# Graph attention, experts, neighbour mean, experts: expert rows stored in (node, choice) order and loaded back whole, weights on ScalarE, norms in six groups, small loads moved

### What is the reference?

```python
edge_index = jnp.stack([src, dst])
x = x + _L0_gnn_ref(_layernorm(x), src, dst, ...)  # two graph attention layers over the edges, 8 heads
x = x + _L0_ffn_ref(_layernorm(x)[None], ...)[0]   # a shared expert, and the sum over the best 2 of 8 of weight * expert
x = x + _L1_gnn_ref(_layernorm(x), ..., edge_index)  # x @ W1.T + b1 + mean of neighbours @ W2.T + b2
x = x + _L1_ffn_ref(_layernorm(x)[None], ...)[0]
return x

def _L1_ffn_ref(x, gate_w, gate_b, w1, b1, w2, b2, gamma, beta):
    topk_vals, topk_idx = jax.lax.top_k(x @ gate_w + gate_b, 2)
    topk_w = softmax(topk_vals)
    h = relu(einsum('bsh,ehf->bsef', x, w1) + b1)
    expert_out = einsum('bsef,efh->bseh', h, w2) + b2
    moe = sum(topk_w[..., None] * take_along_axis(expert_out, topk_idx), axis=2)
    y = x + moe
    return (y - mean(y)) / sqrt(var(y) + EPS) * gamma + beta
```

### Which lines change?

Each expert tile is scattered by GpSimd, seven tiles behind its gather, into a DRAM tensor ordered by choice and node; rows without a node go to spare rows. Each node tile then gets its two expert rows with one plain load from SyncE (six buffers), ScalarE multiplies both by their weights, GpSimd adds them to each other, and VectorE adds the sum to the node rows. Statistics, roots and norms after an expert stage go in six groups of 6, 6, 5, 4, 3 and 1 tiles. The last stage has 20 row buffers in place of 4, and its stores go 18 tiles behind its loads. At the start the first destinations are loaded ahead of the other lists, x comes in thirds after the weights, the second part of the item lists is made inside the feature loop (locals_vector, locals_tensor, keys_sync: the former code of items_vector, items_tensor and items_sync), each lane's keys come in one load instead of three, and the table rows have 6 buffers instead of 3. Expert tiles have 4 output buffers instead of 2. Two memsets of the mean go from VectorE to GpSimd.

```diff
+    FB = 6
+    PICKS, OUTS, BEHIND, YS, NR = 6, 4, 7, 20, 4
+    GROUPS = [range(0, 6), range(6, 12), range(12, 17), range(17, 21), range(21, 24), range(24, NT)]
+    NGR = len(GROUPS)
+    HOOK = 2
...
     def items_scalar(a):
+        with nc.allow_non_contiguous_dma(reason="the first dst of each edge tile"):
+            a.dma_start(first_i, dr["dst"][0:(ET - 1) * P + 1:P].unsqueeze(0)).then_inc(firsts_landed, 16)
...
     def items_sync(q):
-        half = (NT - 1) // 2
-        for a, b in ((0, half), (half, NT - 1)):
+        third = ceil_div(NT - 1, 3)
+        q.wait_ge(firsts_landed, 16)
+        weights_sync(q, 0)
+        for i in range(3):
+            a, b = i * third, min(NT - 1, (i + 1) * third)
             q.dma_start(x[:, a:b, :],
-                        dr["x"][a * P:b * P, :].rearrange("(t p) d -> p t d", p=P)).then_inc(x_landed, 16)
+                        dr["x"][a * P:b * P, :].rearrange("(t p) d -> p t d", p=P)).then_inc(x_landed[i], 16)
         q.wait_ge(pads, 1)
-        q.dma_start(x[0:LAST, NT - 1, :], dr["x"][(NT - 1) * P:N, :]).then_inc(x_landed, 16)
-        weights_sync(q, 0)
-        q.wait_ge(items_ready, NODE_TILES)
-        with nc.allow_non_contiguous_dma(reason="one word per item"):
-            q.dma_start(item_tile.rearrange("(c p) -> p c", p=P), node_tile_i).then_inc(item_row_landed, 16)
-        q.wait_ge(item_row_landed, 16)
-        q.dma_start(item_tile_row, item_tile[0:NI].unsqueeze(0)).then_inc(item_row_landed, 16)
+        q.dma_start(x[0:LAST, NT - 1, :], dr["x"][(NT - 1) * P:N, :]).then_inc(x_landed[2], 16)
...
     def gat_sync(q, layer):
-        if layer == 0:
-            q.wait_ge(items_ready, ITEMS)
-            q.wait_ge(stream_written, 16 * (NIC + 2))
-        lane_loads = lanes_sync(q) if layer == 0 else iter(())
+        lane_loads = iter(())
         for j in range(NT):
+            if layer == 0 and j == HOOK - 1:
+                keys_sync(q)
+                lane_loads = lanes_sync(q)
             n = rows_of(j)
             q.wait_ge(feat_kept, 2 * (layer * NT + j) + 1)
-            q.dma_start(tables[layer][j * P:j * P + n, :], feats[0:n, j % 3, :]).then_inc(table_landed[j % 3], 16)
-            next(lane_loads, None)
-            next(lane_loads, None)
+            q.dma_start(tables[layer][j * P:j * P + n, :], feats[0:n, j % FB, :]).then_inc(table_landed[j % FB], 16)
+            if j > HOOK:
+                next(lane_loads, None)
...
     def gat_vector(v, layer):
         for j in range(NT + 1):
+            if layer == 0 and j == HOOK:
+                locals_vector(v)
...
-        for i in range(NTILES[layer]):
-            q.wait_ge(tout_ready, qi(layer, i))
-            q.dma_start(expert_rows[layer][i * P:(i + 1) * P, :], m.tout[:, i % 2, :]).then_inc(tile_out_landed[i % 2], 16)
+
+    def pairs_sync(q, layer, j):
+
+        m, n = spaces[layer], rows_of(j)
+        if j == 0:
+            for i in range(NTILES[layer] - OUTS, NTILES[layer]):
+                wait_tile_out(q, layer, i)
+        if j >= PICKS:
+            q.wait_ge(pair_added, layer * NT + j - PICKS + 1)
+        rows = pair_rows[layer][1:SPARE_ROWS, :].rearrange("(k t p) d -> t p k d", k=2, p=P)
+        q.dma_start(m.picked[0:n, j % PICKS, :, :], rows[j, 0:n, :, :]).then_inc(picked_landed[j % PICKS], 16)
...
-        for q in range(NTILES[layer] + 3):
+        for q in range(NTILES[layer] + BEHIND):
...
+            if q >= BEHIND:
+                i = q - BEHIND
+                g.wait_ge(tout_ready, qi(layer, i))
+                g.indirect_dma_start(
+                    out=pair_rows[layer],
+                    out_offset=bass.IndirectOffsetOnAxis(ap=m.slot_place[:, i:i + 1], axis=0),
+                    in_=m.touts[i % OUTS], in_offset=None,
+                ).then_inc(tile_out_landed[i % OUTS], 16)
+            if layer == 0 and 4 <= q < NTILES[0] + 3:
...
-        g.wait_ge(second_psum, qi(layer, NTILES[layer] - 1))
-        for q in range(2):
-            g.wait_ge(tile_out_landed[q], tile_out_from[q] + 16 * tile_count(layer, NTILES[layer] - 2 + q, 2))
-        for i in range(NT + 1):
-            if i < NT:
-                if i >= 4:
-                    g.wait_ge(pair_added, 2 * (layer * NT + i - 3))
-                for k in range(2):
-                    at = k * NT + i
-                    g.indirect_dma_start(
-                        out=m.picked[:, i % 4, k, :], out_offset=None, in_=expert_rows[layer],
-                        in_offset=bass.IndirectOffsetOnAxis(ap=m.pair_at[:, at:at + 1], axis=0),
-                    ).then_inc(picked_landed[i % 4], 16)
-            if layer == 1 and i >= 3:
-                gamma_gpsimd(g, i - 3)
+        if layer == 0:
+            g.memset(sums, 0.0).then_inc(ring_ones, 1)
+            g.memset(g_ring[:, :, D:D + 2], 1.0).then_inc(ring_ones, 1)
+        for n, nodes in enumerate(GROUPS):
+            for j in nodes:
+                pairs_gpsimd(g, layer, j)
+            if layer == 1 and n:
+                for j in GROUPS[n - 1]:
+                    gamma_gpsimd(g, j)
         if layer == 1:
-            for j in range(NT - 2, NT):
+            for j in GROUPS[-1]:
                 gamma_gpsimd(g, j)
+
+    def pairs_gpsimd(g, layer, j):
+        rows = spaces[layer].picked[:, j % PICKS, :, :]
+        g.wait_ge(pair_scaled, layer * NT + j + 1)
+        g.tensor_tensor(rows[:, 0, :], rows[:, 0, :], rows[:, 1, :], ALU.add).then_inc(pair_summed, 1)
...
+    def pairs_scalar(a, layer):
+
+        m = spaces[layer]
+        first = 2 if layer == 0 else 3 + NGR
+        done = 0
+        for j in range(NT + 1):
+            if j < NT:
+                wait_picked(a, layer, j)
+                rows = m.picked[:, j % PICKS, :, :]
+                for k in range(2):
+                    o = a.activation(rows[:, k, :], rows[:, k, :], ACT.Copy, scale=m.pair_w[:, k, j:j + 1])
+                o.then_inc(pair_scaled, 1)
+            while done < NGR and (j > GROUPS[done][-1] or j == NT):
+                part = rstd[:, GROUPS[done][0]:GROUPS[done][-1] + 1]
+                a.wait_ge(var_ready, first + done + 1)
+                a.activation(part, part, ACT.Sqrt).then_inc(root_ready, 1)
+                done += 1
...
-        if layer == 0:
-            v.wait_ge(x_shared, NT)
-            for j in range(NT):
-                v.wait_ge(picked_landed[j % 4], picked_landed_from[j % 4] + 32 * slot_count(0, j, 4))
-                v.scalar_tensor_tensor(x[:, j, :], m.picked[:, j % 4, 0, :], m.pair_w[:, 0, j:j + 1], x[:, j, :],
-                                       ALU.mult, ALU.add).then_inc(pair_added, 1)
-                v.wait_ge(pair_added, 2 * j + 1)
-                v.scalar_tensor_tensor(x[:, j, :], m.picked[:, j % 4, 1, :], m.pair_w[:, 1, j:j + 1], x[:, j, :],
-                                       ALU.mult, ALU.add).then_inc(pair_added, 1)
-        else:
+        if layer == 1:
             last_vector(v)
...
     def mean_sync(q):
-        q.wait_ge(pair_added, 2 * NT)
+        q.wait_ge(second_psum, qi(0, NTILES[0] - 1))
         sorted_back_sync(q)
         for n, name in ((0, "L1_gnn_W1"), (1, "L1_gnn_W2")):
             q.dma_start(wa[:, n, :, :], dr[name].rearrange("(o p) i -> p o i", p=P)).then_inc(mean_w_landed, 16)
         for n, name in ((0, "L1_gnn_b1"), (1, "L1_gnn_b2")):
             q.dma_start(b12[:, n, :], dr[name].partition_broadcast(P)).then_inc(mean_w_landed, 16)
+        for i in range(NT + 2 * PICKS):
+            if i < NT:
+                pairs_sync(q, 0, i)
+            if i >= 2 * PICKS:
+                j = i - 2 * PICKS
+                n = rows_of(j)
+                q.wait_ge(norm_row, j + 1)
+                q.dma_start(norm_table[j * P:j * P + n, :], n_rows[0:n, j % NR, :]).then_inc(norm_landed[j % 4], 16)
         for n, name in ((0, "L1_ffn_gamma"), (1, "L1_ffn_beta")):
-            q.dma_start(gamma_beta[:, n, :], dr[name].partition_broadcast(P)).then_inc(mean_w_landed, 16)
-        for j in range(NT):
-            n = rows_of(j)
-            q.wait_ge(norm_row, j + 1)
-            q.dma_start(norm_table[j * P:j * P + n, :], n_rows[0:n, j % 4, :]).then_inc(norm_landed[j % 4], 16)
+            q.dma_start(gamma_beta[:, n, :], dr[name].partition_broadcast(P)).then_inc(shared_landed, 16)
...
+    def group_stats(v, layer, n, row):
+
+        m, nodes = spaces[layer], GROUPS[n]
+        for j in list(nodes) + [None]:
+            if j is not None:
+                if layer == 1:
+                    v.wait_ge(y_landed[j % 4], y_value(j))
+                v.wait_ge(pair_summed, layer * NT + j + 1)
+                v.tensor_tensor(row(j), row(j), m.picked[:, j % PICKS, 0, :], ALU.add).then_inc(pair_added, 1)
+            i = nodes[-1] if j is None else j - 1
+            if i >= nodes[0]:
+                v.wait_ge(pair_added, layer * NT + i + 1)
+                vo(v.bn_stats(stats[:, i, :], row(i)))
+        vo.wait()
+        for j in nodes:
```

(177 more changed lines are left out.)

110 lines of the change are left out of this document (47 added, 63 removed).

### Where does the old version spend its time?

How to read it: one execution, slowest core, us unless ns; L and a number is a source line. 1 busy time by engine, 2 the same in 40 slices (tenths; PEclk the granted TensorE clock), 3 DMA queues, 4 the chain that set the end, 5 groups by cost and what they waited for, 6 DMA issues and landing times.

```text
span 3176.5 us, 39840 instructions
## 1 busy us (share of the span) xinstructions
PE 2159.2 (68%) x10661; PEld 1739.0 (55%) x10662; DVE 1768.4 (56%) x4215; ACT 1059.0 (33%) x2852; POOL 1939.4 (61%) x1926
## 2 busy tenths in 40 slices
PE   2477767765877777369999999315555556449970
PEld 1255545544555555268889999314343335449960
DVE  4678987883777777924122222255554445614437
ACT  0287556644566666222233333100000001113320
POOL 1477767724777777777776664437777773025337
PEclk9678887776677777669999999659997777569995
DMA  3455455524555555140311111253333333142224
GB/s 84 119 133 134 125 123 135 136 79 120 130 134 135 133 135 134 28 167 1 107 36 38 38 38 34 72 197 113 103 103 103 104 103 63 49 129 72 71 77 135
DMA packets 221542, 315.34 MB, mean 99 GB/s; under 512 B 73552, under 2 KB 167631, under 8 KB 221039
## 3 DMA queue, kind: packets, MB, share of 16 engines
q0 software_dynamic: 83088, 196.26, 23.6%
q1 hardware_dynamic: 137778, 116.14, 12.4%
q10 hardware_dynamic: 460, 0.40, 0.0%
HBM read 276.75 MB, written 36.29 MB: 99 GB/s over the span
## 4 chain that ended last, share of the span: by engine, by line
PE 32%; POOL 13%; issue 4%; DMA 4%; DVE 4%; SPq 2%; ACT 0%; DVEq 0%; another core or an unknown queue 0%; POOLq 0%; ACTq 0%
PE bank L1635 10%; POOL arena L1989 10%; PE bank L1724 10%; PE bank L1677 3%; POOL arena L1509 3%; PE bank L1692 3%; PE bank L2048 2%; DMA arena<-norm_table,arena 2%; PE bank L1656 1%; PE bank L1610 1%; PE bank L1712 1%; PE bank L2015 1%; PE bank L1601 1%; SPq L1469 1%; SPq L1450 1%
## 5 line engine op out<-in xcount | busy, mean ns | idle before, releaser
L651 POOL DMA_INDIRECT arena<-table,arena x830 | 804.9, 970 | 367.4 <-issue 232.4
L787 PE MATMUL bank<-arena 128*128 128x264 f32 x1660 | 616.7, 520 | 184.6 <-DVE arena L983 118.2
L787 PEld LDWEIGHTS bank<-arena 128*128 128x128 f32 x1660 | 387.1, 252 | 297.3 <-DVE arena L958 85.9
L1989 POOL DMA_INDIRECT arena<-norm_table,arena x415 | 403.2, 972 | 171.1 <-issue 119.4
L1261 POOL DMA_INDIRECT sorted_places<-edge_value,edge_place x391 | 396.6, 1014 | 121.2 <-issue 121.2
L1492 POOL DMA_INDIRECT arena<-token_rows,arena x120 | 165.3, 1377 | 385.7 <-PE bank L1712 229.8
L2048 PE MATMUL bank<-arena 128*128 128x258 f32 x830 | 268.3, 479 | 184.8 <-DMA arena<-norm_table,arena 176.5
L1635 PE MATMUL bank<-arena 128*128 128x128 f32 x2816 | 337.6, 277 | 0.2 <-DVE arena L1923 0.2
L1568 ACT ACTIVATE arena<-bank,arena 128x128 f32<-128x128 f32 x704 | 200.6, 368 | 392.9 <-PE bank L1635 392.9
L983 DVE TENSOR_TENSOR arena<-arena,bank 128x264 f32 x830 | 313.6, 423 | 31.1 <-PE bank L787 26.9
L2048 PEld LDWEIGHTS bank<-arena 128*128 128x128 f32 x830 | 185.3, 234 | 261.1 <-DMA arena<-norm_table,arena 219.4
(11 more groups left out here) (303 smaller groups left out, 2995.7 us busy)
## 6 DMA issues: line engine op xcount, KB each, us to landing
arena<-local_rows SPq DMA_DIRECT2D x206, 128.0 KB
arena<-in_L_ffn_w SPq DMA_DIRECT2D x32, 512.0 KB, 8.2
expert_rows<-arena SPq DMA_DIRECT2D x120, 128.0 KB
arena<-table,arena POOLq DMA_INDIRECT x830
arena<-in_L_ffn_W1p SPq DMA_DIRECT2D x8, 1024.0 KB, 15.8
arena<-in_L_ffn_W2p SPq DMA_DIRECT2D x8, 1024.0 KB, 12.3
arena<-norm_table,arena POOLq DMA_INDIRECT x415
table<-arena SPq DMA_DIRECT2D x48, 132.0 KB, 2.5
```

Of the source, the lines that this page charges most:

```text
L651: g_.indirect_dma_start(out=ring[:, c % (RING * G), :], out_offset=None, in_=tables[layer], in_offset=bass.IndirectOffsetOnAxis(ap=item_sr ...
L787: p.matmul(bank[SUM_BANKS[i % 4]][:, 0:ROW], sum_hot[:, (g % 3) * G + k, :], ring[:, i % (RING * G), :], start=True, stop=True).then_inc(s ...
L1989: g_.indirect_dma_start(out=g_ring[:, (g % 4) * G + k, 0:D], out_offset=None, in_=norm_table, in_offset=bass.IndirectOffsetOnAxis(ap=s_dst ...
```

### How long did it take before?

| what | us |
|---|---|
| median of 3 runs | 3184.04 |
| the profiled execution | 3177.87 |
| span of its trace | 3176.5 |
| busy in the span: TensorE / VectorE / ScalarE / GpSimd | 2159.2 / 1768.4 / 1059.0 / 1939.4 |
| chain that ended last: TensorE / GpSimd / issue / DMA / VectorE | 32% / 13% / 4% / 4% / 4% |
| mean granted TensorE clock | 0.808 of full speed |

### Did it help?

Run time went down by 3.1%.

The changed kernel takes 3083.86 us (median of 4 runs, 3075.78 to 3085.65) against 3182.47 us before in the same comparison: ratio 0.9687, 95% interval 0.9666 to 0.9708, 98.6 us less.

A forecast was written before the change was run, and what follows sets the result against it. The start gathers and the two stage ends were taken to bound the kernel, the ends because little else runs beside them. 28 + 48 + 25 - 8 = 93 us off 3184.04 gives about 3091 us, 8 in 10 between 3058 and 3124.

The forecast's parts named there:

- Start: Before the first table gather: norms needing only first destinations and thirds of x, plus six table buffers, take 28 us off.
- Middle: Last expert row to first neighbour gather: 110 us becomes about 62, paced by SyncE's issues; 48 us off.
- Tail: From 3078.04 us to the span's end: 98 us, then SyncE issues of 63 us and about 10 at the ends; 25 off.
- Added: Expert loops: a GpSimd scatter per tile, near 1.3 us, fills its waits for TensorE; 6 us and 2 us added.
- The strongest way to be slower: Both expert loops: scatters at 1.7 us pace them by 1 us a tile, 120 us, giving 3211 us; slower 0.03.

### Why the forecast of 3091 us came out, and which step of it was wrong

The main cause of the 98.6 us is that the expert rows of each node tile are no longer gathered by GpSimd, 50 indirect gathers in series at the end of each expert stage. With the gathers alone put back into the changed kernel it took 3171.5 us in place of 3083.9 us, 88 us more: 37 us between the first experts and the neighbour mean, and 50 us at the end. The second cause is the earlier start: alone in the kernel before it took 32.8 us off (3149.3 us, interval 22 to 42).

The 88 us are more than the 42.2 + 20.6 = 62.8 us that these two stretches gained, since the changed kernel also gives GpSimd the adds of the two expert rows: gathers and an add come to 3.3 us a tile there, against 2.5 us for two gathers at 1.25 us from start to start before. The adds fit GpSimd because the gathers left it.

*Start, forecast 28 us.* The first table gather came 33.1 us sooner in the trace (111.6 to 78.5 us), and 27.7 to 33.9 us sooner over five traces with the same start code. It was read from the wait for the table and for three table buffers; both shrank, the former from 74.6 to 51.7 us and the latter from 17.5 to 6.4 us. From the first to the last table gather of the attention layers, where only the number of table buffers changed, the changed kernel's profiled execution took 1170.3 us against 1160.8 before and 1161.6 to 1164.1 in the four experiments. So 23.7 us of the 33.1 were left there. The kernels of the experiments with the same code up to there did not lose as much, so the loss is not one of the new start; why it came is open.

*Middle, forecast 48 us, measured 42.2.* The stretch was rightly seen as all that runs, with the gathers, statistics and norms in series. The step that failed is its pace (the one for SyncE's issues): "After the change SyncE paces it: 512 rows of 1 KB took 2.51 us to issue, so a pair load of 256 rows takes an estimated 1.25 us". A pair load took 0.43 us to issue (minimum, median and longest ns of all 50):

```profile
L1516 SPq DMA_DIRECT2D arena<-pair_rows x50: 293/432/607, 1990.5 to 3054.4; - x50
```

Here is the run of loads of the kernel before from which the 2.51 us were taken (the chain; L1469 issues 512 KB each), and the row of 2800 to 2840 us (the last two numbers are the DMA engines' busy share and GB/s):

```profile
2804.99 0.38 SPq L1469
2805.38 0.04 issue
2805.42 0.51 SPq L1469
2805.93 0.04 issue
2805.97 1.94 SPq L1469
...
2817.71 1.42 SPq L1469
```

```profile
2800.00:2840.00 40.00, 4.44 (x20) 4.10 (x21) 2.15 (x4) 0.41 (x2) 5.12 (x6) 0.50 0.82 224
```

The first two loads took 0.38 and 0.51 us; only behind them, with the DMA engines 82% busy, does an issue take 1.42 us. The 2.51 us was the longest of 16, and no price by rows: the first load of the same 512 rows took 0.38 us, and 256 rows took 0.43. That the later ones waited for earlier data to move is what the busy engines suggest; no run tested it. The Trainium skill's page "DMA: Bandwidth & Descriptors" (section "Issuing engines are not separate DMA queues") says that the time to start a DMA on a sequencer is usually small relative to the DMA itself. The trace agrees: 0.43 us to issue a pair load, 4.4 us until it lands.

SyncE's queue of the changed kernel in the middle shows waits in place of issue (L1516 loads pairs, L2050 stores normed rows; the first row holds 13 issues of 0.36 to 0.47 us and their waits for a row buffer):

```profile
1990.47 15.13 SPq L1516 DMA_DIRECT2D arena<-pair_rows  x13
2013.67 0.33 SPq L2050 DMA_DIRECT2D norm_table<-arena  x1
2014.05 0.43 SPq L1516 DMA_DIRECT2D arena<-pair_rows  x1
...
2019.66 0.43 SPq L1516 DMA_DIRECT2D arena<-pair_rows  x1
2025.66 0.33 SPq L2050 DMA_DIRECT2D norm_table<-arena  x1
```

After 13 loads the queue stands until 2013.67 us for the first normed row, and again until 2025.66 us. Loads stand behind stores in one queue, stores wait for a group's norms, and a group waits for its loads. The norms wait as well: normed rows have four buffers (NR), and VectorE stood until a store had landed (total us, times, longest us):

```profile
DVE arena L438 <- DMA norm_table<-arena: 12.2, 6, 4.6
```

Of the 12.2 us, 7.6 lie between two groups' adds, ahead of the next add. So 25 tiles took 44.4 us from the first add to the last; the forecast of 47 us was near it for a wrong reason, which is luck. With two loads a tile in place of one, 50 issues more, the kernel was 4 us slower, within the noise, and not 20. With one group of 25 tiles, where neither a store stands between the loads nor a norm between the adds, the adds took 28.4 us, and the statistics and norms behind them took the gain back: 3081.0 us. How the 16 us divide between the queue and the four buffers was not tested. What the middle lost against the forecast lies at its ends, 14.5 us ahead of the first add (the mean's biases, 4.92 us from issue to landing, and the index arithmetic are in front of it on VectorE) and 9.1 us behind the last, 23.6 us where some 15 were put.

*Tail, forecast 25 us, measured 20.6.* SyncE's issue was the pace put there too, 63 us of it. In the trace the adds of 25 tiles run over 58 us and VectorE is busy for 45.3 of the 54 us from 3018 to 3072 us. Part of that is its own length: two of its groups (the last add and the norm), after and then before the change (count, busy us, mean ns, idle before):

```profile
L2298 DVE TENSOR_TENSOR x_nodes<-x_nodes,arena 128x256 f32<-128x256 f32 x25 | 16.7, 729 | 0.0
L2292 DVE TENSOR_SCALAR arena<-arena,ln_mean_var,ln_rstd 128x256 f32<-128x256 f32 x25 | 14.3, 635 | 0.2
```

```profile
L2184 DVE TENSOR_TENSOR x_nodes<-x_nodes,arena 128x256 f32<-128x256 f32 x25 | 10.6, 425 | 17.8 <-POOL arena L2151 17.8
L2191 DVE TENSOR_SCALAR arena<-arena 128x256 f32<-128x256 f32 x25 | 10.4, 418 | 0.9
```

The last add went from 425 to 729 ns and the norm from 418 to 635 ns while GpSimd adds and multiplies beside them, 10 us over the two. The trace itself divides them: of the 25 last adds, the 9 that met no operation of GpSimd took 0.41 us and the 16 that met an add or a multiply 0.91 us on average; of the norms, 6 took 0.41 us and 19 took 0.71 us. No run moved those operations away. Loads behind stores played a smaller part: the queue stood 8.9 us for the first finished tile with six pair loads to go, and two adds behind it waited 3.4 us.

*Added, forecast 8 us, measured none.* The scatters cost nothing: the middle part of the first expert loop steps at 7.25 us a tile before and after, because GpSimd had waited 1.5 us a tile for TensorE there (74.8 us over 49 tiles) and a scatter takes 0.98 us and 0.30 us of gap. That reading held; what was wrong is the 8 us put on top. The row gathers, which fell from 1735 to 992 ns, made no room: three edge scatters a tile rose from 983 to 1229 ns, as much again. The strongest way to be slower, scatters that pace both loops by 1 us a tile, did not come: the scatter took 0.98 and not 1.7 us, and in the second loop the stretch from the first neighbour gather to the last bias add was 952.5 us against 955.5 before.

In sum 33.1 us at the first gather, 42.2 and 20.6 us make 95.9 us; 3.3 us of it are lost between them in this execution, which leaves 92.6 us. The stretches were the right ones, but that the total came within 1 us of the forecast 93 is in part luck: start and loops came out better by 5 and 8 us, middle and tail worse by 6 and 4, and the price behind the last two was wrong.

### What carries over to other kernels?

Where an engine gathers rows in series at the end of a stage, put the order into the scatter that the loop has time for, and load whole: the two loops hid 56 and 64 scatters, and the change took 63 us off two stage ends. A DMA issue is priced from the first of a run of issues, not from one behind several large ones: 0.38 us against 1.4 to 2.5 us here. Where loads and the stores that depend on them alternate in one queue, look for the waits between them first: splitting a norm into groups gave nothing here while they did. Groups with all loads ahead of the stores, or with more buffers for normed rows, were not run.

### What did the runs show of the hardware that was not expected?

GpSimd's indirect DMAs are longer beside a long copy of VectorE (128x2048 numbers, 1.23 us). One such pair in the kernel before, and one in the changed kernel:

```profile
1704.76 1.86 POOL L1492 DMA_INDIRECT arena<-token_rows,arena  x1 [1.59 <-PE bank L1712]
1705.28 1.23 DVE L1920 COPY arena<-arena 128x2048 f32 x1
```

```profile
1707.20 1.47 POOL L1287 DMA_INDIRECT sorted_places<-edge_value,edge_place  x1 [0.30 <-issue]
1707.33 1.23 DVE L1994 COPY arena<-arena 128x2048 f32 x1
```

Of the 39 row gathers from 1620 to 1900 us in the kernel before, 33 started 0.5 us ahead of the copy, took 1.85 to 1.86 us and ended 0.12 us behind it; five of the other six took 0.99 us. In the changed kernel none of 39 met the copy and all took 0.99 us. But 44 of 117 edge scatters met it, and took 1.68 us on average against 0.96 us for the rest: the added scatter changed which instruction meets the copy and saved GpSimd next to nothing. The Trainium skill's page "SBUF — State Buffer" (section "SBUF: two separate sides") says that VectorE in a two-port mode, or with two inputs in SBUF against a GpSimd operation that reads SBUF, and GpSimd lock each other out for a whole instruction. The trace agrees in both directions: the gather that ends right behind the copy, and VectorE's add of two SBUF inputs at 0.91 us on average beside GpSimd's adds and multiplies and 0.41 us without them. Beside GpSimd's gathers alone the add was no longer: 21 of the 25 last adds of the kernel before ran beside one, and took 0.425 us.

The mean granted clock of TensorE differed between kernels that run the same instructions in the attention stage: 0.67 of full speed from 199 to 239 us in the changed kernel (a mean of its two levels, 1.2 and 2.4 GHz), 0.73 with one group in the middle and 0.83 with two loads a tile, where the last table gather started at 1239.9 and 1241.7 us in place of 1248.7 us. Over all of the attention stage it was 0.76 in each of the three, and the kernel at 0.73 ended sooner than that at 0.83, so this stretch does not account for the later end. Why it differed is open.
